# Second attention layer: who lowers and who masks the second block's score banks

## The chip, the cores and the metric

The program runs on one core of a Trainium2 chip. A core has five engines that run side by side and meet only at semaphores: TensorE (PE in the rows, its weight loads PEld), VectorE (DVE), ScalarE (ACT), GpSimd (POOL) and SyncE (SP, which only issues transfers here). The metric is the device time of one execution in microseconds (us).

## What is computed

Input is `x` of 32 sequences by 256 tokens by 128 features in fp32. Four layers follow one another, each with a layer norm ahead of it and a residual around it:

```python
x = x + _L0_attn_a_ref(_layernorm(x), W_qkva, gamma)      # gated scan
x = x + _L0_ffn_ref(_layernorm(x), ...)                   # 8 experts, top 2
x = x + _L0_attn_b_ref(_layernorm(x), wq, wk, wv, wo)     # linear attention, 16 heads of 8
x = x + _L0_ffn_ref(_layernorm(x), ...)
```

The change touches the third one only. Its core, for one sequence, with q = elu(x wq) + 1 and k = elu(x wk) + 1, is a causal sum:

```python
S_kv = S_kv + jnp.einsum('bhd,bhe->bhde', kt, vt)
z = z + kt
num = jnp.einsum('bhd,bhde->bhe', qt, S_kv)
den = jnp.einsum('bhd,bhd->bh', qt, z)[..., None] + EPS      # out = num / den, then @ wo
```

q and k are positive, so every score q·k is positive too.

## The kernel before

The 64 tiles of 128 tokens lie in SBUF for the whole run, in two halves of 32 tiles. Each layer goes over both halves; the second attention layer, `layer_b(h)`, does one sequence (256 tokens, two blocks of 128) in a step, 16 steps in a half, 32 in all. In the time line below half 0 lies at 389 to 551 us and half 1 at 572 to 742 us; between and behind them `gates` computes the expert logits of that half, and behind the second half the experts of the last layer follow.

The causal sum of a sequence is computed as masked scores. Inside a block the scores of all key tokens against all query tokens are computed by TensorE (`score`, L725), the ones above the diagonal are set to zero, and the result is multiplied with the values (`weigh`, L748). Between the blocks a state is used (`states`, L692, and the last matmul of `weigh` in the second block, L752).

The scores of a block fill four banks of PSUM, banks 3 to 6, one for each group of 32 features (four heads). A group is a matmul on 32 of the array's rows. The groups go in pairs: pair 0 is banks 3 and 4, pair 1 is banks 5 and 6. Both blocks use the same four banks, so a block's scores of a pair can be written only when the other block's scores of that pair have been masked. Masking copies from PSUM to SBUF (`scores`, which lives in `t_rows`) and is done in one of two ways:

- VectorE multiplies a pair (128x1024 elements) with the 0/1 matrix `causal` (L1415). TensorE then has nothing to do beyond the scores.
- TensorE first adds a very negative number above the diagonal to each bank (L732: a bf16 matmul of `ident_b` with `not_causal`, one for each bank, on all 128 rows of the array), and ScalarE then takes Relu of the pair (L1023). This is called lowering here.

Before the change three of the four pairs of a step go the first way and one, the second block's pair 1, the second.

Nothing is scheduled by a planner: each engine runs its own list in the order in which the code is written, and 32 steps are the same but for the first, the last, and what the halves add to VectorE: in half 0 statistics of other tiles (steps 0 to 3 and 8 to 15) and one chain of small operations behind step 3 (`scale_b`); in half 1, behind each of the steps 0 to 5, a piece of the routing of the first half's tokens (`route_first` to `route_steps`). GpSimd works beside it: in half 0 it gathers expert rows and adds them with tensor operations, in half 1 it scatters rows. The order of one step is in `step` of each engine. On TensorE: `project` the next sequence (L674, L679), `turn_reciprocals` (L708), score block 1, `weigh` block 0, `turn_keys` (L687), `weigh` block 1 (with L752), `states` (L692), `denominators` (L698), `turn` (L665), `back` (L759), score block 0 of the next sequence. On VectorE: mask block 0 pairs 0 and 1, `add` (L1443), mask block 1 pair 0, `features` (L1398), `key_sums` (L1405), `query_sums` (L1410), `divide` (L1438), statistics (L1186), `reciprocals` (L1423, L1425), `states` (L1431). On ScalarE: `norm` (L971), the exponential (L983, L985), `values` (L991), `turned_reciprocals` (L1018), mask block 1 pair 1 (L1023), `split_queries` (L1000), `turned_keys` (L1007), `turned_copy` (L978), `spread_reciprocals` (L1012).

Of the kernel before, what the change touches and what calls it, by code (L numbers as in the profile page):

```python
# [22 lines left out]
ACT = mybir.ActivationFunctionType  # L23
# [35 lines left out]
def is_at(step, n):  # L59
    return isinstance(step, int) and step == n  # L60


def wait(eng, sem, value):

    if not isinstance(value, int) or value > 0:
        eng.wait_ge(sem, value)


def build_hybrid(nc, x_in, w_qkva, gamma, b_wq, b_wk, b_wv, b_wo, norm_w, gate_w, w1, b1, w2, b2, x_out):
# [26 lines left out]
    with ExitStack() as ctx:  # L96
# [3 lines left out]
        def sem(name):  # L100
            return ctx.enter_context(nc.semaphore(name))

        ps = ctx.enter_context(nc.psum_tensor("ps", [P, 8, 512], F32))
# [175 lines left out]
        b_scored = sem("b_scored")  # L279
        b_masked_dve = sem("b_masked_dve")  # L280
        b_masked_act = sem("b_masked_act")
# [23 lines left out]
        def scores_of(h):  # L305

            return t_rows[:, h, :, :].rearrange("p (t g k) d -> p t g k d", t=2, g=4)
# [197 lines left out]
        def _(pe):  # L505
# [148 lines left out]
            def layer_b(h):  # L654

                scores = scores_of(h)
                n0 = h * B_STEPS
# [53 lines left out]
                def score(n, b, blk, pair):  # L711
                    if blk == 0:
                        pe.wait_ge(b_queries_split, n0 + n + 1)
                        if pair == 0:
                            wait(pe, b_masked_dve, 3 * (n0 + n))
                        else:
                            wait(pe, b_masked_act, n0 + n)
                    else:
                        pe.wait_ge(b_masked_dve, 3 * (n0 + n) + 1 + pair)
                    by_act = blk == 1 and pair == 1  # L720
                    for g in (2 * pair, 2 * pair + 1):
                        rows = slice(32 * g, 32 * g + 32)
                        tokens = slice(blk * P, (blk + 1) * P)
                        bank = ps[:, 3 + g, :].rearrange("p (k i) -> p k i", k=4)
                        last = nc.tensor.matmul(bank, qk[rows, b, 1, tokens], qx[rows, b, :, tokens], start=True,  # L725
                                                stop=not by_act, tile_position=(32 * g, 0), skip_group_check=True)
                        if not by_act:
                            last.then_inc(b_scored, 1)
                    if by_act:
                        for g in (2 * pair, 2 * pair + 1):  # L730
                            bank = ps[:, 3 + g, :].rearrange("p (k i) -> p k i", k=4)
                            nc.tensor.matmul(bank, ident_b[:, :],  # L732
                                             not_causal[:, :].rearrange("p (a i) -> p a i", a=1).to_broadcast([P, 4, P]),
                                             start=False, stop=True, skip_group_check=True).then_inc(b_scored, 1)

                def weigh(n, b, blk):
                    pe.wait_ge(b_masked_dve, 3 * (n0 + n) + 2 + blk)
                    out = ps[:, 7, blk * P:(blk + 1) * P]
                    if blk == 0:
                        wait(pe, b_divided, n0 + n)  # L740
                        wait(pe, b_added, n0 + n)
                    else:
                        pe.wait_ge(b_masked_act, n0 + n + 1)
                        pe.wait_ge(b_states_masked, n0 + n + 1)
                    for k in range(4):
                        for g in range(4):
                            q = slice(32 * g, 32 * g + 32)
                            last = nc.tensor.matmul(out[q, :], vx[:, b, blk, k * P + g * 32:k * P + g * 32 + 32],  # L748
                                                    scores[:, blk, g, k, :], start=(k == 0), stop=(k == 3 and blk == 0),
                                                    tile_position=(0, 32 * g), skip_group_check=True)  # L750
                    if blk == 1:
                        last = nc.tensor.matmul(out, state[:, b, 0:P], qk[:, b, 0, P:2 * P], start=False, stop=True,  # L752
                                                skip_group_check=True)
                    last.then_inc(b_weighed, 1)
# [64 lines left out]
        def _(act):  # L819
# [142 lines left out]
            def layer_b(h):  # L962

                scores = scores_of(h)
                n0 = h * B_STEPS

                def norm(m, b):
                    wait(act, b_turned, n0 + m - 1)
                    for t in range(2):
                        tile = h * HT + 2 * m + t  # L970
                        last = nc.scalar.activation(b_xn[:, b, t, :], tile_of(x, tile), ACT.Identity,  # L971
                                                    bias=n_bias[:, bass.ds(tile, 1)], scale=n_scale[:, bass.ds(tile, 1)])
                    last.then_inc(b_normed, 1)
# [6 lines left out]
                def exponential_of(m):  # L980
                    act.wait_ge(b_qk_projected, n0 + m + 1)
                    wait(act, b_features, n0 + m)
                    nc.scalar.activation(b_exp[:, :], ps[:, 1, :], ACT.Relu, scale=-1.0).then_inc(b_negated, 1)  # L983
                    act.wait_ge(b_negated, n0 + m + 1)
                    nc.scalar.activation(b_exp[:, :], b_exp[:, :], ACT.Exp, scale=-1.0).then_inc(b_exponential, 1)  # L985
# [31 lines left out]
                    wait(act, b_divided, n0 + m - 1)  # L1017
                    nc.scalar.copy(recT[:, b, :], ps[:, 0, 0:S]).then_inc(b_rec_copied, 1)  # L1018

                def mask(n):  # L1020
                    act.wait_ge(b_scored, 8 * (n0 + n) + 8)
                    wait(act, b_weighed, 2 * (n0 + n))
                    nc.scalar.activation(scores[:, 1, 2:4, :, :].rearrange("p g k i -> p (g k i)"),  # L1023
                                         ps[:, 5:7, :].rearrange("p g i -> p (g i)"), ACT.Relu).then_inc(b_masked_act, 1)

                def step(n, b):
                    more = not isinstance(n, int) or n + 1 < B_STEPS
                    further = not isinstance(n, int) or n + 2 < B_STEPS
                    if further:
                        norm(n + 2, b)  # L1030
                    if more:
                        exponential_of(n + 1)
                        values(n + 1, 1 - b)
                    turned_reciprocals(n, b)
                    mask(n)
                    if more:
                        split_queries(n + 1, 1 - b, (0, 1))
                        turned_keys(n + 1)
                        split_queries(n + 1, 1 - b, (2, 3))
                    if further:  # L1040
                        turned_copy(n + 2)
                    if more:
                        spread_reciprocals(n + 1)
# [37 lines left out]
        def _(dve):  # L1081
# [306 lines left out]
            def layer_b(h):  # L1388

                scores = scores_of(h)  # L1390
                n0 = h * B_STEPS
# [20 lines left out]
                def mask(n, blk, pair):  # L1412
                    dve.wait_ge(b_scored, 8 * (n0 + n) + 4 * blk + 2 * pair + 2)
                    wait(dve, b_weighed, 2 * (n0 + n) + blk - 1)
                    nc.vector.tensor_tensor(scores[:, blk, 2 * pair:2 * pair + 2, :, :].rearrange("p g k i -> p (g k) i"),  # L1415
                                            ps[:, 3 + 2 * pair:5 + 2 * pair, :].rearrange("p g (k i) -> p (g k) i", k=4),
                                            causal[:, :].rearrange("p (a i) -> p a i", a=1).to_broadcast([P, 8, P]),
                                            ALU.mult).then_inc(b_masked_dve, 1)
# [32 lines left out]
                def step(n, b):  # L1451
                    more = not isinstance(n, int) or n + 1 < B_STEPS
                    mask(n, 0, 0)
                    mask(n, 0, 1)
                    if not is_at(n, 0):
                        add(n - 1)
                    mask(n, 1, 0)
                    if more:
                        features(n + 1, 1 - b)
                        key_sums(n + 1, 1 - b)  # L1460
                        query_sums(n + 1, 1 - b)
                    divide(n, b)
                    if not is_at(n, 0):
                        batch_stats(n - 1)
                    if more:
                        reciprocals(n + 1)
                        states(n + 1, 1 - b)
# [85 lines left out]
```

## Time and profile before

| | us |
|---|---|
| median of 3 runs (1048.28 to 1051.25) | 1050.75 |
| the profiled execution, its own time | 1052.74 |
| its span, first to last instruction | 1050.6 |
| TensorE busy | 797.3 (76%) |
| VectorE busy | 545.4 (52%) |
| ScalarE busy | 572.3 (54%) |
| GpSimd busy | 577.9 (55%) |

The busy shares are means over very different stages. For this change only the two stretches of the second attention layer count, and in them who waits for whom inside a step. A row of the time line merges instructions of one line that follow one another; its first two numbers are the start and the time from the first start to the last end, and "x8" is how many records it holds. An fp32 matmul leaves two records.

### The profile page before, as it was taken

What the parts mean: (1) busy time and instruction counts of PE and PEld (TensorE: products, weight loads), DVE (VectorE), ACT (ScalarE), POOL (GpSimd) and SP (SyncE); (2) the same over time, 40 slices, a digit from 0 to 9 for tenths busy, and PEclk for the clock granted to TensorE, in tenths of its full rate; (3) what the DMA queues carried; (4) which work ended last, traced back from release to release, by engine and by line L of the source; (5) the groups of instructions that cost most, each with busy time, mean ns of one, the idle gap of its engine ahead of it and who ended that gap; (6) DMA issues with size and microseconds to landing.
All of it is one profiled execution on the core that took longest, in us unless ns stands there. A gap on an engine that the chain in (4) does not pass through costs nothing. (4 is left out here: it accounts for less than half of the span.)

```text
span 1050.6 us, 22789 instructions
## 1 busy us (share of the span) xinstructions
PE 797.3 (76%) x6381; PEld 567.2 (54%) x6382; DVE 545.4 (52%) x1414; ACT 572.3 (54%) x1465; POOL 577.9 (55%) x617
## 2 busy tenths in 40 slices
PE   0955861999999849899986899999769999993000
PEld 0533431887788736565654555665457878882000
DVE  6685774111112757789874777777451121145122
ACT  0335531887788636466636655665458868872000
POOL 5402777776277777789200005773027756775774
PEclk9977965899999959899997999999569999997555
DMA  9900112455465412110000001111015545655222
GB/s 267 380 32 13 53 52 74 151 167 170 128 174 167 124 31 54 53 40 0 0 1 1 2 2 37 52 50 58 1 49 170 169 148 163 176 166 151 72 72 75
DMA packets 77432, 98.38 MB, mean 94 GB/s; under 512 B 14104, under 2 KB 65200, under 8 KB 76080
## 3 DMA queue, kind: packets, MB, share of 16 engines
q1 hardware_dynamic: 57952, 60.84, 18.5%
q0 software_dynamic: 16384, 33.59, 10.8%
q10 hardware_dynamic: 3024, 3.09, 1.0%
q8 instruction: 33, 0.54, 0.2%
q14 instruction: 39, 0.32, 0.1%
HBM read 45.04 MB, written 52.43 MB: 93 GB/s over the span
## 5 line engine op out<-in xcount | busy, mean ns | idle before, releaser
L458 POOL DMA_INDIRECT tok_rows<-t_rows,slot x256 | 249.5, 975 | 318.7 <-DVE slot L1319 241.6
L469 POOL DMA_INDIRECT got<-exp_rows,slot x256 | 246.1, 961 | 118.9 <-issue 76.8
L1340 DVE TENSOR_TENSOR o_sb<-ps,b_all 128x256 f32<-128x256 f32 x160 | 68.0, 425 | 279.8 <-PE ps L640 158.4
L640 PE MATMUL ps<-w2T,hT 128*128 x1280 | 183.4, 287 | 26.9 <-DVE o_sb L1340 14.3
L640 PEld LDWEIGHTS ps<-w2T,hT 128*128 128x128 f32 x1280 | 158.7, 193 | 72.9 <-issue 70.6
L630 PE MATMUL ps<-tT,w1s 128*128 128x256 f32 x640 | 168.6, 387 | 4.1 <-ACT tT L932 1.9
L950 ACT ACTIVATE hT<-ps,w1s 128x256 f32<-128x256 f32 x320 | 133.2, 467 | 5.7 <-PE ps L630 5.6
L1415 DVE TENSOR_TENSOR t_rows<-ps,causal 128x1024 f32<-128x1024 f32 x96 | 114.5, 1221 | 23.4 <-PE ps L725 21.9
L630 PEld LDWEIGHTS ps<-tT,w1s 128*128 128x128 f32 x640 | 111.2, 194 | 14.0 <-issue 2.9
L725 PE MATMUL ps<-qx,qk 32*128 32x512 f32 x512 | 104.3, 662 | 11.4 <-DVE t_rows L1415 11.3
L935 ACT COPY w1s<-w1T 128x258 f32 x160 | 65.2, 408 | 53.6 <-issue 53.1
L1379 DVE SCALAR_TENSOR_TENSOR x<-got,prob,x 128x128 f32<-128x128 f32 x160 | 45.8, 348 | 62.4 <-DMA got<-exp_rows,slot 61.5
L932 ACT COPY tT<-ps 128x256 f32<-128x256 f32 x160 | 59.1, 369 | 31.5 <-PE ps L622 25.6
L748 PE MATMUL ps<-t_rows,vx 128*32 128x128 f32 x2048 | 74.7, 291 | 0.0
L622 PE MATMUL ps<-ident,ts 128*128 128x128 f32 x320 | 62.1, 279 | 14.7 <-DMA ts<-tok_rows 13.9
L748 PEld LDWEIGHTS ps<-t_rows,vx 128*32 128x32 f32 x2048 | 57.0, 117 | 19.8 <-DVE t_rows L1415 9.9
L1023 ACT ACTIVATE t_rows<-ps 128x1024 f32<-128x1024 f32 x32 | 32.8, 1024 | 59.1 <-PE ps L732 59.1
L1186 DVE BATCH_NORM_STATS2 stats<-x 128x6 f32<-128x128 f32 (+1 forms) x256 | 56.9, 281 | 11.1 <-DMA x<-in_L_attn_a_x 9.0
L940 ACT ACTIVATE x<-x,res_bias,res_scale (+1 forms) x128 | 62.5, 488 | 0.0
L1000 ACT ACTIVATE qx<-qk,head_pick 128x256 f32<-128x256 f32 x128 | 57.8, 502 | 1.6 <-DVE qk L1398 1.6
L725 PEld LDWEIGHTS ps<-qx,qk 32*128 32x128 f32 x512 | 29.0, 186 | 40.9 <-DVE t_rows L1415 33.1
L576 PE MATMUL ps<-ident,t_rows 128*128 128x128 f32 x128 | 27.9, 366 | 30.5 <-DVE t_rows L1182 30.2
(178 smaller groups left out, 1132.8 us busy)
## 6 DMA issues: line engine op xcount, KB each, us to landing
ts<-tok_rows SPq DMA_DIRECT2D x160, 128.0 KB
exp_rows<-o_sb SPq DMA_DIRECT2D x160, 128.0 KB
tok_rows<-got SPq DMA_DIRECT2D x10, 1024.0 KB, 11.4
tok_rows<-t_rows,slot POOLq DMA_INDIRECT x256, 2.2
got<-exp_rows,slot POOLq DMA_INDIRECT x256
out_x<-x SPq DMA_DIRECT2D x8, 512.0 KB, 3.3
got<-in_L_ffn_w ACTq DMA_DIRECT2D x1, 1024.0 KB, 13.2
b_all<-in_L_ffn_b ACTq DMA_DIRECT2D x1, 512.0 KB, 6.0
```

The costliest lines, as they stand in the source:

```text
L458: pool.indirect_dma_start(tok_rows[h], bass.IndirectOffsetOnAxis(ap=slot[:, k, h, t:t + 1], axis=0), t_rows[:, h, t, :], None).then_inc(sc ...
L469: pool.indirect_dma_start(got[:, k, t, :], None, exp_rows[h], bass.IndirectOffsetOnAxis(ap=slot[:, k, h, t:t + 1], axis=0)).then_inc(gathe ...
L622: last = nc.tensor.transpose(ps[:, k % 2, s * P:(s + 1) * P], ts[:, k, s, :], ident[:, :])
L630: last = nc.tensor.matmul(ps[:, 2 + b, c * SLOTS:(c + 1) * SLOTS], w1s[:, b, c * P:(c + 1) * P], tT[:, b, :], start=True, stop=True)
L640: last = nc.tensor.matmul(ps[:, 4 + b, s * P:(s + 1) * P], hT[:, b, c, s * P:(s + 1) * P], tile_of(w2T, e * HC + c), start=(c == 0), stop= ...
L725: last = nc.tensor.matmul(bank, qk[rows, b, 1, tokens], qx[rows, b, :, tokens], start=True, stop=not by_act, tile_position=(32 * g, 0), sk ...
L748: last = nc.tensor.matmul(out[q, :], vx[:, b, blk, k * P + g * 32:k * P + g * 32 + 32], scores[:, blk, g, k, :], start=(k == 0), stop=(k = ...
L935: nc.scalar.copy(w1s[:, b, :], tile_of(w1T, e)).then_inc(e_w1_copied, 1)
L940: nc.scalar.activation(tile_of(x, t), tile_of(x, t), ACT.Identity, bias=res_bias[:, bass.ds(t, 1)], scale=res_scale[:, bass.ds(t, 1)]).the ...
L950: last = nc.scalar.activation(hT[:, b, c, :], ps[:, 2 + b, c * SLOTS:(c + 1) * SLOTS], ACT.Gelu, bias=w1s[:, b, HID + c:HID + c + 1])
L1340: nc.vector.tensor_tensor(o_sb[:, k, :, :], ps[:, 4 + k % 2, 0:SLOTS].rearrange("p (s d) -> p s d", d=D), b2_all[:, bass.ds(e, 1), :].to_b ...
L1415: nc.vector.tensor_tensor(scores[:, blk, 2 * pair:2 * pair + 2, :, :].rearrange("p g k i -> p (g k) i"), ps[:, 3 + 2 * pair:5 + 2 * pair, ...
```

## The change

The second block's pair 0 goes the second way too. TensorE lowers it right behind its scores, ScalarE masks it with a Relu of its own (two Relus in a row, `mask(n, 0)` and `mask(n, 1)`), and VectorE's mask of it goes. The counts on which the engines wait are changed to fit: `b_masked_dve` counts two masks a step, `b_masked_act` two as well, and block 0's scores of the next sequence wait for ScalarE's masks of both pairs.

```diff
                 def score(n, b, blk, pair):
                     if blk == 0:
                         pe.wait_ge(b_queries_split, n0 + n + 1)
-                        if pair == 0:
-                            wait(pe, b_masked_dve, 3 * (n0 + n))
-                        else:
-                            wait(pe, b_masked_act, n0 + n)
+                        wait(pe, b_masked_act, 2 * (n0 + n) - 1 + pair)
                     else:
-                        pe.wait_ge(b_masked_dve, 3 * (n0 + n) + 1 + pair)
-                    by_act = blk == 1 and pair == 1
+                        pe.wait_ge(b_masked_dve, 2 * (n0 + n) + 1 + pair)
+                    by_act = blk == 1
...
-                def mask(n):
-                    act.wait_ge(b_scored, 8 * (n0 + n) + 8)
+                def mask(n, pair):
+                    act.wait_ge(b_scored, 8 * (n0 + n) + 6 + 2 * pair)
                     wait(act, b_weighed, 2 * (n0 + n))
-                    nc.scalar.activation(scores[:, 1, 2:4, :, :].rearrange("p g k i -> p (g k i)"),
-                                         ps[:, 5:7, :].rearrange("p g i -> p (g i)"), ACT.Relu).then_inc(b_masked_act, 1)
+                    nc.scalar.activation(scores[:, 1, 2 * pair:2 * pair + 2, :, :].rearrange("p g k i -> p (g k i)"),
+                                         ps[:, 3 + 2 * pair:5 + 2 * pair, :].rearrange("p g i -> p (g i)"), ACT.Relu
+                                         ).then_inc(b_masked_act, 1)
...
                     turned_reciprocals(n, b)
-                    mask(n)
+                    mask(n, 0)
+                    mask(n, 1)
...
                     if not is_at(n, 0):
                         add(n - 1)
-                    mask(n, 1, 0)
                     if more:
                         features(n + 1, 1 - b)
```

On TensorE, in any step, from the turned reciprocals to the first block's values. Before, both pairs' scores stand in one row and one lowering follows:

```order
L708 MATMUL ps<-ident,recx 128x128 x2
L725 MATMUL ps<-qx,qk 128x512 x4
L732 MATMUL ps<-not_causal,ident_b 128x512 x2
L748 MATMUL ps<-t_rows,vx 32x128 x16
L687 MATMUL ps<-ident,qk 128x128
```

The same place in the changed kernel (three line numbers lower from here on: L722 is `score`, L729 the lowering, L745 `weigh`):

```order
L708 MATMUL ps<-ident,recx 128x128 x2
L722 MATMUL ps<-qx,qk 128x512 x2
L729 MATMUL ps<-not_causal,ident_b 128x512 x2
L722 MATMUL ps<-qx,qk 128x512 x2
L729 MATMUL ps<-not_causal,ident_b 128x512 x2
L745 MATMUL ps<-t_rows,vx 32x128 x16
L687 MATMUL ps<-ident,qk 128x128
```

The first pair's lowering now stands between the two pairs of scores, and the two pairs no longer follow each other directly.

On VectorE, in the second step of half 0, from the masks of block 0 to the query sums, before:

```order
L1415 TENSOR_TENSOR t_rows<-ps,causal 128x1024 x2
L1443 TENSOR_TENSOR x<-x,ps 128x256
L1415 TENSOR_TENSOR t_rows<-ps,causal 128x1024
L1398 SCALAR_TENSOR_TENSOR qk<-ps,b_exp 128x512
L1405 SCALAR_TENSOR_TENSOR zc<-one_row,qk 128x256
L1410 TENSOR_TENSOR qz<-zc,qk 128x256
L1438 TENSOR_TENSOR yq<-ps,yq 128x256
```

and in the changed kernel (one line number lower):

```order
L1414 TENSOR_TENSOR t_rows<-ps,causal 128x1024 x2
L1442 TENSOR_TENSOR x<-x,ps 128x256
L1397 SCALAR_TENSOR_TENSOR qk<-ps,b_exp 128x512
L1404 SCALAR_TENSOR_TENSOR zc<-one_row,qk 128x256
L1409 TENSOR_TENSOR qz<-zc,qk 128x256
L1437 TENSOR_TENSOR yq<-ps,yq 128x256
```

The features, key sums and query sums of the next sequence move up by one mask. On ScalarE nothing but the mask itself changes: one Relu of 128x1024 becomes two in a row at the same place.

## Rows read from the trace of the kernel before

**Rows 1.** Windows: busy us of PE, PEld, DVE, ACT, POOL; granted clock, DMA.

```profile
442.00:544.00 102.00, 100.05 (x1124) 61.76 (x1116) 86.83 (x168) 62.23 (x152) 56.70 (x51) 1.00 0.05 13
643.00:735.00 92.00, 91.02 (x1046) 56.77 (x1038) 68.87 (x130) 57.82 (x141) 58.21 (x60) 1.00 0.16 53
...
436.00:442.00 6.00, 6.00 (x57) 2.91 (x59) 3.21 (x5) 2.47 (x6) 4.53 (x5) 0.50 0.19 55
```

**Rows 2.** Waits, 385 to 745 us: waiting <- waited for, us, times, longest.

```profile
ACT t_rows L1023 <- PE ps L732: 59.1, 32, 6.5
DVE yq L1438 <- PE ps L752: 42.4, 28, 4.2
PEld ps L725 <- DVE t_rows L1415: 33.1, 40, 3.7
...
PEld ps L698 <- DVE qz L1410: 1.7, 4, 0.6
```

**Rows 3.** Time line, one middle step: start, us, what, idle before.

```profile
522.33 2.36 DVE L1415 TENSOR_TENSOR t_rows<-ps,causal 128x1024 f32<-128x1024 f32 x2 [0.18 <-PE ps L725]
...
523.84 2.03 PE L725 MATMUL ps<-qx,qk 32*128 32x512 f32 x8
...
524.74 0.30 PEld L725 LDWEIGHTS ps<-qx,qk 32*128 32x128 f32 x4 [0.61 <-DVE t_rows L1415]
...
525.04 1.23 DVE L1415 TENSOR_TENSOR t_rows<-ps,causal 128x1024 f32<-128x1024 f32 x1
...
525.80 0.61 PE L732 MATMUL ps<-not_causal,ident_b 128*128 128x512 bf16 x2
...
526.34 1.08 PE L748 MATMUL ps<-t_rows,vx 128*32 128x128 f32 x32
526.45 1.02 ACT L1023 ACTIVATE t_rows<-ps 128x1024 f32<-128x1024 f32 x1 [1.31 <-PE ps L732]
...
527.61 1.08 PE L748 MATMUL ps<-t_rows,vx 128*32 128x128 f32 x32
...
529.14 0.42 DVE L1438 TENSOR_TENSOR yq<-ps,yq 128x256 f32<-128x256 f32 x1 [1.10 <-PE ps L752]
```

**Rows 4.** Groups by form, 520 to 542 us, the lowering.

```profile
L732 PE MATMUL ps<-not_causal,ident_b 128*128 128x512 bf16 x4 | 1.2, 384 | 0.0
```

**Rows 5.** Time line of PE, first two steps of half 0.

```profile
394.87 1.14 PE L725 MATMUL ps<-qx,qk 32*128 32x512 f32 x8
395.94 0.60 PE L732 MATMUL ps<-not_causal,ident_b 128*128 128x512 bf16 x2
396.48 1.08 PE L748 MATMUL ps<-t_rows,vx 128*32 128x128 f32 x32
397.94 0.33 PE L687 MATMUL ps<-ident,qk 128*128 128x128 f32 x1 [0.39 <-DVE qk L1398]
...
403.72 1.95 PE L725 MATMUL ps<-qx,qk 32*128 32x512 f32 x8
...
406.13 1.08 PE L748 MATMUL ps<-t_rows,vx 128*32 128x128 f32 x32
```

**Rows 6.** Time line of PE, the step behind `scale_b` in half 0.

```profile
434.87 3.21 PE L725 MATMUL ps<-qx,qk 32*128 32x512 f32 x8 [3.44 <-DVE t_rows L1415]
...
438.97 1.94 PE L748 MATMUL ps<-t_rows,vx 128*32 128x128 f32 x32
```

**Rows 7.** Time line of PE and DVE, a step with routing, half 1.

```profile
592.61 2.26 PE L725 MATMUL ps<-qx,qk 32*128 32x512 f32 x8 [0.73 <-DVE t_rows L1415]
...
595.34 1.08 PE L748 MATMUL ps<-t_rows,vx 128*32 128x128 f32 x32
...
598.15 0.42 DVE L1438 TENSOR_TENSOR yq<-ps,yq 128x256 f32<-128x256 f32 x1 [1.21 <-PE ps L752]
```

**Rows 8.** Time line of POOL, behind the layer.

```profile
718.24 0.96 POOL L458 DMA_INDIRECT tok_rows<-t_rows,slot  x1 [0.30 <-issue]
778.47 0.96 POOL L458 DMA_INDIRECT tok_rows<-t_rows,slot  x1 [59.27 <-DVE slot L1319]
```

More of the change, by code:

```diff
@@ L736, in weigh @@
                 def weigh(n, b, blk):
-                    pe.wait_ge(b_masked_dve, 3 * (n0 + n) + 2 + blk)
                     out = ps[:, 7, blk * P:(blk + 1) * P]
                     if blk == 0:
+                        pe.wait_ge(b_masked_dve, 2 * (n0 + n) + 2)
                         wait(pe, b_divided, n0 + n)
@@ L742, in weigh @@
                     else:
-                        pe.wait_ge(b_masked_act, n0 + n + 1)
+                        pe.wait_ge(b_masked_act, 2 * (n0 + n) + 2)
                         pe.wait_ge(b_states_masked, n0 + n + 1)
```

## The prediction

> **What bounds the kernel now.** I read first the windows, then the waits, then the time line of single steps.
>
> In both stretches of the second attention layer the windows show TensorE busy for practically the whole time, at a granted clock of 1.00 (2.4 GHz), while VectorE is busy for 85% and 75% of it, ScalarE for 61% and 63% [rows 1]. So a step lasts as long as TensorE's own list, plus what TensorE waits for. The waits say what that is: TensorE's weight loads of the scores wait 33.1 us in 40 places for VectorE's masks, and its denominators only 1.7 us in 4 places for VectorE's query sums. VectorE in its turn waits 42.4 us in 28 places for the end of the second block's `weigh` before it divides, and ScalarE 59.1 us for the lowering [rows 2]. Both helpers are early almost everywhere.
>
> One wait is TensorE's in every ordinary step: 0.61 us before the second block's pair 1, for VectorE's mask of the first block's pair 1 [rows 3]. It looks like free room for the new lowering. The reader is to check that with the distances in the same rows. Pair 0's scores begin at 523.84, pair 1's at 524.74, 0.90 later. From the begin of pair 1 to the lowering behind it it is 1.06 (524.74 to 525.80), and from there to the next matmul of another kind 0.54 (525.80 to 526.34) [rows 3]. A pair therefore needs 1.06 from its begin until a lowering can follow, and pair 1 begins before pair 0 has used its own 1.06. The wait is covered by pair 0's own scores; TensorE isn't really free in it. The step without any wait shows the same from the other side: there both pairs together take 1.07 (394.87 to 395.94), since the four groups lie on different rows of the array and run at once [rows 5].
>
> **What is added on TensorE.** Per step two lowering matmuls, between the pairs. New order: pair 0 1.06, lowering 0.54, pair 1 1.06, lowering 0.54, together 3.20 from pair 0's begin to `weigh`'s. VectorE's mask for pair 1 is done by 0.90 and pair 1 now begins at 1.60, so that wait is gone in every step whose pair 0 doesn't itself wait longer than now. What it costs is 3.20 less what the same distance is now:
>
> - 16 middle steps: 523.84 to 526.34 is 2.50 [rows 3], so 0.70 each, 11.2 us. In four of them (those beside GpSimd's tensor operations) TensorE now also waits for the query sums, 1.7 us in all [rows 2]; these come 1.23 earlier without the mask before them, so this goes back: 9.5 us.
> - 6 steps like the second of half 0, where the masks come a little earlier: 403.72 to 406.13 is 2.41 [rows 5], 0.79 each, 4.7 us.
> - The first step of each half, with no wait at all: 394.87 to 396.48 is 1.61, so 1.59; but the 0.39 that `turn_keys` waits there for the features [rows 5] goes, as the features no longer stand behind a mask. 1.20 each, 2.4 us.
> - 5 steps in which pair 0 waits for a late mask at full clock (three with routing, the last of each half): 592.61 to 595.34 is 2.73 [rows 7], 0.47 each, 2.4 us.
> - 3 such steps that run into a stretch at half clock (1.2 GHz; one is 434.87 to 438.97, with 0.50 granted in its window, after TensorE had stood 3.44 us [rows 1, 6]). I take twice the 0.47 of the full clock: 0.94 each, 2.8 us.
>
> Sum: 9.5 + 4.7 + 2.4 + 2.4 + 2.8 = 21.8 us over 32 steps, 0.68 a step.
>
> The trace doesn't show a lowering with scores behind it. From below: the two lowering records take 0.61 together and one alone 384 ns [rows 3, 4], so the second adds 0.22 and two need at least 0.45 of the array. With 0.45 in place of 0.54 the sum is 2.9 us less: 19. From above: if pair 1's weights are loaded only when the lowering's record has ended (0.61) and take their own 0.30 [rows 3], it is 0.91 in place of 0.54, and the sum is 11.8 more: 34. I take 0.54, the distance to the matmul behind a lowering now, a change of tile shape too. Below nothing it can't go: the instructions stand in one list and lengthen it, and the only wait that they could fill is counted above.
>
> The Trainium skill (TensorEngine Tiling (Array Packing), Key Properties) says that a change of the tiling mode drains TensorE. The change puts two more such changes into each step. Read as "the next kind starts when the last record has ended", the lowering would cost 0.61 in place of 0.54 and the whole about 1075. The rows show a drain or something shorter, and can't tell the two apart.
>
> **What is removed on VectorE.** One mask of 1.23 us a step [rows 3], 39 us of busy time, of which TensorE gets back only the 1.7 and 0.8 us above: VectorE's next work after the query sums, `divide`, begins when TensorE's `weigh` ends, in the middle steps (1.10 idle before it) and in the routing steps as well (1.21) [rows 3, 7].
>
> **What is added on ScalarE.** One Relu of 1.02, 33 us. It begins 0.65 after the lowering (525.80 to 526.45) [rows 3]. The first would run from 1.71 to 2.73 after pair 0's begin, the second from 3.31 to 4.33, and `weigh` of block 1 would be due at 3.20 + 1.27 (526.34 to 527.61) = 4.47. The Relu ends 0.14 before it, exactly as now (527.47 against 527.61). Behind the waiting masks stand `split_queries` and `turned_keys`; they move with the second Relu by the same 0.70 as TensorE does, so nobody waits longer for them. The new wait of block 0's scores for ScalarE's mask of pair 0 ends half a step earlier.
>
> **Behind the layer.** The end of each half is a serial chain, VectorE's statistics and `gates`, so each lost us is lost at the end. GpSimd can't absorb it: it is done with the first half's scatter at 719 us and waits 59.27 for the slots of the second [rows 8].
>
> The profiled execution took 1052.74, so the same one would take 1074.5. It lies 2.0 above the median of the runs; against that median, 1050.75 + 21.8 = **1072.6 us**, 2.1% slower.
>
> **Rivals.**
> - *The lowering fits the wait.* If it could begin 0.36 after pair 0's begin it would be over at 0.90 and cost nothing; in the middle steps only the 1.7 us of query sums would be left, as a gain, against 3 us in the first steps. About 1051, not slower. For it: the 0.61 of idle. Against: 1.06 from a pair's begin to its lowering, in rows at both places. It decides only if the lowering is ready by 0.36; 4%.
> - *VectorE sets the pace of the slow steps.* Four beside GpSimd and six with routing or `scale_b`, each 1.23 back: 12.3, less the 1.7 counted, 1062. For it: VectorE is 85% busy, and these are the long steps. Against: it idles before `divide` even there. 5%. The Trainium skill (the same page, PSUM Bottleneck) advises to share the emptying of PSUM between ScalarE and VectorE, which speaks for the change only if this rival holds.
> - *ScalarE becomes the bound.* If its first Relu starts so late that the second queues behind it, up to 1.02 - 0.14 = 0.88 more a step, 28 us: 1101. Against: the two lowerings lie 1.60 apart, more than one Relu. 3%.
> - *The changes of tile shape are dear*, the upper bound above: about 1080 to 1085. 13%.
> - The forecast, 1067 to 1079, 75%.
>
> **How the numbers follow.** A change under 0.3% (3.2 us) can't be told from none. Slower gets the forecast, the dear changes, ScalarE, VectorE's rival: 96%, of which I take 1 off for what I haven't seen; the fitting lowering is shared, 3% within 0.3%, 2% faster. The range reaches down to 1064 (nearly VectorE's case; also the lower bound and stretches at half clock that fall away) and up to 1081 for the dear changes.
>
> **What would show it right or wrong.** Right: in a middle step, 1.06 from pair 0's scores to the first lowering, 1.6 to pair 1's, 3.20 to `weigh`; steps of 9.3 us become 10.0; TensorE's waits for VectorE's masks (33.1 us) shrink to the routing steps; VectorE's idle before `divide` grows to about 3. Wrong: a wait of `weigh` for ScalarE's Relu, a step of 9.3 still, or pair 1 beginning later than 1.8 after pair 0.

## The result and the profile after

| | before | changed |
|---|---|---|
| median, us | 1051.0 (4 runs, 1048.28 to 1052.19) | 1072.0 (4 runs, 1069.07 to 1076.81) |
| ratio of the runs | | 1.0208, 95% interval 1.0164 to 1.0252 |
| span of the profiled execution | 1050.6 | 1071.5 |
| VectorE busy | 545.4 | 505.7 |
| ScalarE busy | 572.3 | 605.2 |
| TensorE busy | 797.3 | 819.3 |

The change makes the kernel 2.1% slower; the interval lies clear of no change and takes in 2%. VectorE lost 40 us of work, ScalarE gained 33, TensorE 22, and the time followed TensorE.

The windows of the changed kernel, in the middle of both halves (columns as in [rows 1]):

```profile
453.00:551.00 98.00, 98.00 (x1082) 58.46 (x1084) 67.39 (x144) 69.85 (x154) 48.81 (x44) 1.00 0.03 8
678.00:755.00 77.00, 77.00 (x855) 45.67 (x854) 44.64 (x92) 55.39 (x122) 44.60 (x46) 1.00 0.16 52
```

TensorE has no gap left at all; VectorE's share fell from 85 and 75% to 69 and 58%. The waits, as in [rows 2], from 385 to 770 us:

```profile
DVE yq L1437 <- PE ps L749: 106.0, 32, 5.9
ACT t_rows L1020 <- PE ps L729: 51.3, 64, 4.8
...
PEld ps L722 <- DVE t_rows L1414: 13.9, 11, 3.9
```

TensorE's waits for VectorE's masks fell from 33.1 us in 40 places to 13.9 in 11: 11.0 of it where VectorE routes or scales, 1.2 in the last step of each half, and three of 0.17 in middle steps. There is no row any more for a wait for the query sums. VectorE waits for `weigh` 106.0 us in place of 42.4. So one engine's wait was taken away and the time still grew: the wait had been covered. The time line of a middle step says by what, beside [rows 3]:

```profile
533.71 1.13 PE L722 MATMUL ps<-qx,qk 32*128 32x512 f32 x4
...
534.77 0.61 PE L729 MATMUL ps<-not_causal,ident_b 128*128 128x512 bf16 x2
...
535.31 1.13 PE L722 MATMUL ps<-qx,qk 32*128 32x512 f32 x4
535.42 1.02 ACT L1020 ACTIVATE t_rows<-ps 128x1024 f32<-128x1024 f32 x1 [0.41 <-PE ps L729]
...
536.37 0.61 PE L729 MATMUL ps<-not_causal,ident_b 128*128 128x512 bf16 x2
...
536.91 1.08 PE L745 MATMUL ps<-t_rows,vx 128*32 128x128 f32 x32
537.01 1.02 ACT L1020 ACTIVATE t_rows<-ps 128x1024 f32<-128x1024 f32 x1 [0.57 <-PE ps L729]
...
538.18 1.08 PE L745 MATMUL ps<-t_rows,vx 128*32 128x128 f32 x32
...
539.71 0.42 DVE L1437 TENSOR_TENSOR yq<-ps,yq 128x256 f32<-128x256 f32 x1 [3.03 <-PE ps L749]
...
543.69 1.13 PE L722 MATMUL ps<-qx,qk 32*128 32x512 f32 x4
```

From the begin of pair 0: 1.06 to its lowering, 1.60 to pair 1, 2.66 to the second lowering, 3.20 to `weigh`, against 2.50 before. The second Relu ends at 538.03 and `weigh` of block 1 starts at 538.18, so ScalarE costs nothing new. The step is 9.98 long (533.71 to 543.69).

**Where the 20.9 us of span came from.** I divided each profiled execution at three marks on VectorE: its first features of the layer, the small copy that settles the statistics behind the layer's second half (L1090 here, L1091 before), and the copy of the expert logits behind the `gates` that follow.

| profiled execution | up to the layer | the layer | settled to logits | behind |
|---|---|---|---|---|
| before | 386.2 | 355.9 | 22.8 | 285.7 |
| changed | 388.4 | 377.7 | 18.8 | 286.6 |
| difference | +2.2 | +21.8 | -4.0 | +0.9 |

The layer grew by 21.8, and the gates behind it, whose instructions the change doesn't touch, shrank by 4.0. That part was not in the forecast. The windows of that stretch, before and changed:

```profile
742.10:764.90 22.80, 16.77 (x112) 11.02 (x112) 10.36 (x49) 11.82 (x32) 0.00 (x0) 0.51 0.00 1
```

```profile
766.10:784.90 18.80, 12.48 (x112) 8.14 (x112) 10.31 (x49) 11.38 (x32) 0.00 (x0) 0.82 0.00 1
```

The same 112 matmul records kept TensorE busy for 16.77 us at a granted clock of 0.51 and for 12.48 at 0.82; VectorE worked as long as before (10.36 and 10.31), ScalarE nearly so (11.82 and 11.38). Inside the layer the clock went the other way, in the steps that wait for routing. The changed kernel's third step of half 1:

```profile
617.44 1.13 PE L722 MATMUL ps<-qx,qk 32*128 32x512 f32 x4 [1.66 <-DVE t_rows L1414]
618.50 0.61 PE L729 MATMUL ps<-not_causal,ident_b 128*128 128x512 bf16 x2
619.04 1.91 PE L722 MATMUL ps<-qx,qk 32*128 32x512 f32 x4
620.88 1.03 PE L729 MATMUL ps<-not_causal,ident_b 128*128 128x512 bf16 x2
621.84 1.94 PE L745 MATMUL ps<-t_rows,vx 128*32 128x128 f32 x32
...
624.11 1.94 PE L745 MATMUL ps<-t_rows,vx 128*32 128x128 f32 x32
```

After 1.66 us of standing still, the second pair, its lowering and the values of both blocks run at half speed: 1.91 for a pair instead of 1.13, 1.94 for the values instead of 1.08. The windows from this step's first scores to the next step's, and the same two for the third step from there, before and changed:

```profile
603.85:616.15 12.30, 11.35 (x109) 6.63 (x109) 8.22 (x17) 4.99 (x11) 0.00 (x0) 0.86 0.01 1
638.49:649.60 11.11, 11.10 (x107) 6.42 (x108) 8.10 (x17) 5.12 (x11) 8.62 (x9) 0.85 0.16 53
```

```profile
617.44:631.82 14.38, 13.44 (x111) 7.34 (x112) 7.09 (x16) 6.02 (x12) 0.00 (x0) 0.76 0.00 1
655.47:668.57 13.10, 13.10 (x110) 7.23 (x110) 6.88 (x16) 6.14 (x12) 10.05 (x11) 0.74 0.16 53
```

Each took 2.0 to 2.1 us more, at a granted clock 0.10 to 0.11 lower, where 0.94 had been forecast.

The layer's own end went the other way again. From the last step's turned reciprocals to the settling, before and changed:

```profile
731.84:742.09 10.25, 7.86 (x86) 4.63 (x82) 5.46 (x10) 1.40 (x2) 0.00 (x0) 0.83 0.00 0
756.66:766.07 9.41, 6.92 (x88) 3.47 (x84) 4.33 (x10) 2.42 (x3) 0.00 (x0) 1.00 0.01 3
```

It is 0.84 us shorter in the changed kernel, at 1.00 granted instead of 0.83, although a lowering is added in it.

### The profile page after: what moved, and what is told of

Same layout as the page of the kernel before. It is cut to its first block and busy times, and to the rows that moved or that the text cites. A ratio compares the mean times of both kernels' runs of the same rounds, so it can differ in the third digit from the quotient of the medians.

```text
span 1071.5 us, 22901 instructions
## 1 busy us (share of the span) xinstructions
PE 819.3 (76%) x6445; PEld 569.6 (53%) x6446; DVE 505.7 (47%) x1382; ACT 605.2 (56%) x1497; POOL 576.6 (54%) x617
## 5 line engine op out<-in xcount | busy, mean ns | idle before, releaser
L722 PE MATMUL ps<-qx,qk 32*128 32x512 f32 x512 | 113.8, 668 | 11.6 <-DVE t_rows L1414 11.6
L1020 ACT ACTIVATE t_rows<-ps 128x1024 f32<-128x1024 f32 x64 | 65.6, 1024 | 51.3 <-PE ps L729 51.3
L1414 DVE TENSOR_TENSOR t_rows<-ps,causal 128x1024 f32<-128x1024 f32 x64 | 75.3, 1219 | 19.3 <-PE ps L722 18.5
L745 PE MATMUL ps<-t_rows,vx 128*32 128x128 f32 x2048 | 73.2, 286 | 0.2
L745 PEld LDWEIGHTS ps<-t_rows,vx 128*32 128x32 f32 x2048 | 54.9, 114 | 20.0 <-issue 15.5
L1437 DVE TENSOR_TENSOR yq<-ps,yq 128x256 f32<-128x256 f32 x32 | 13.6, 425 | 106.0 <-PE ps L749 106.0
L622 PEld LDWEIGHTS ps<-ident,ts 128*128 128x128 f32 x320 | 41.2, 145 | 17.8 <-issue 16.0
```

The lines of the kernel that those rows point to most:

```text
L622: last = nc.tensor.transpose(ps[:, k % 2, s * P:(s + 1) * P], ts[:, k, s, :], ident[:, :])
L1020: nc.scalar.activation(scores[:, 1, 2 * pair:2 * pair + 2, :, :].rearrange("p g k i -> p (g k i)"), ps[:, 3 + 2 * pair:5 + 2 * pair, :].re ...
```

## The experiments

Theory: TensorE's list bounds the layer, and the cost is the lowering that stands between the two pairs, so that the second pair neither overlaps with the first nor starts behind VectorE's mask. Rivals: the lowering itself is free and the loss comes from ScalarE or the new waits; VectorE sets the pace of the slow steps. The profiles of all runs, divided at the same marks:

| profiled execution | the layer | settled to logits | span |
|---|---|---|---|
| before | 355.9 | 22.8 | 1050.6 |
| before, again | 355.2 | 22.8 | 1049.6 |
| changed | 377.7 | 18.8 | 1071.5 |
| changed, again | 377.6 | 18.8 | 1067.3 |
| pairs together | 379.2 | 22.8 | 1072.2 |
| lowering alone | 380.5 | 18.8 | 1070.4 |
| Relu alone | 350.2 | 18.5 | 1042.5 |
| before, `back` later | 348.3 | 22.8 | 1046.4 |
| changed, `back` later | 380.7 | 18.8 | 1074.0 |

**The changed kernel again.**

> The changed kernel once more, nothing edited. Theory (TensorE's own list is longer): about 1072 us again, steps of 9.97 us in the middle, and the two routing steps that cost 2.0 us more than before (steps 2 and 5 of half 1) again run in a stretch at half clock of 6.8 us where before it was 3.4. If that length is chance, they are nearer to 0.9 us more than before in this profile and the layer is 2 us shorter.

1071.74 us (1069.0 to 1074.33), ratio 1.0195 (1.0148 to 1.0242). The layer again 377.6, middle steps 9.97 and 10.00. The two routing steps again 14.37 and 13.05 us long:

```profile
613.20:627.60 14.40, 13.44 (x111) 7.40 (x112) 7.12 (x16) 6.02 (x12) 0.00 (x0) 0.76 0.00 1
651.30:664.30 13.00, 13.00 (x111) 6.90 (x111) 6.85 (x16) 6.15 (x12) 9.95 (x11) 0.74 0.15 50
```

The lower clock in these two steps came back, in two profiles of two.

**The kernel before again.**

> The kernel before once more, for a second profile. Theory: TensorE's clock in the gates behind the layer's second half is what made that part 4.0 us shorter in the changed kernel (22.80 us from the last settling to the logits before, 18.83 after, in both its profiles); if it belongs to the kernel and not to the run, this profile shows 22.8 again, at half clock throughout. If it is chance of the run, 18.8. The layer itself 336 us from the first to the last step.

1052.08 us, ratio 0.9995 (0.9971 to 1.0018). The layer took 355.2 us against 355.9; between the turned reciprocals of its first and its last step lie 337.0 us (337.3 in the first profile), where 336 had been expected. Its gates again took 22.8 us, at half clock throughout:

```profile
741.10:763.90 22.80, 16.77 (x112) 11.02 (x112) 10.35 (x49) 11.83 (x32) 0.00 (x0) 0.51 0.00 1
```

So the 4.0 us that the changed kernel gets back there came in two profiles of two against two of two. What in the layer's end decides it stays open; I made no run for it.

**The lowering alone.** The kernel before, with pair 0 lowered too; VectorE still masks it.

```diff
-                    by_act = blk == 1 and pair == 1
+                    by_act = blk == 1
```

> The kernel before with TensorE's half of the change alone: pair 0 of block 1 is lowered too, VectorE still masks it. Theory: the whole cost is here, 0.70 in a middle step; and VectorE's refund (1.7 us of waits for the query sums, 0.8 in the first steps) is missing: 1073 to 1077 us. Rival (the lowering fits TensorE's wait, and the loss comes from ScalarE or from the new waits): 1051 us.

1072.29 us (1071.36 to 1073.36), ratio 1.0191 (1.0146 to 1.0236). A middle step of this kernel:

```profile
534.44 1.13 PE L725 MATMUL ps<-qx,qk 32*128 32x512 f32 x4
535.50 0.61 PE L732 MATMUL ps<-not_causal,ident_b 128*128 128x512 bf16 x2
536.04 1.13 PE L725 MATMUL ps<-qx,qk 32*128 32x512 f32 x4
...
537.10 0.60 PE L732 MATMUL ps<-not_causal,ident_b 128*128 128x512 bf16 x2
537.63 1.08 PE L748 MATMUL ps<-t_rows,vx 128*32 128x128 f32 x32
```

1.06, 1.60, 2.66, 3.19: the changed kernel's distances, with ScalarE's one Relu and its waits as before. The whole cost is TensorE's. The median lies just below the 1073 to 1077 expected. The layer is 2.8 us longer than the changed one's, as VectorE's refund is missing: TensorE waits 2.1 us in two places for the query sums, and the two steps in which it does took 11.90 and 10.76 us in place of 9.97. The medians can't tell that much apart (1072.29 against 1071.74), the layer's length in the profiles can. The layer's end took 9.45 us at 1.00 granted here, with VectorE's mask still in it, so the 0.84 saved there is mostly the clock's and not the missing mask's.

**The Relu alone.** The changed kernel without the new lowering. Pair 0 of block 1 then keeps its scores above the diagonal.

```diff
-                    by_act = blk == 1
+                    by_act = blk == 1 and pair == 1
```

> The changed kernel without the new lowering: ScalarE takes Relu of pair 0 as it stands, so that pair's scores above the diagonal stay in the sum. TensorE's list is that of the kernel before. Theory: steps of 9.28 and 9.37 us as before, 9.3 beside GpSimd too, 2 to 3 us less than before in all, 1048 us. Rival (VectorE sets the pace of ten slow steps): 12 us less, 1039 us. Rival (ScalarE's second Relu costs): above 1053 us.

1046.4 us against 1053.18 measured beside it, ratio 0.9947 (0.9921 to 0.9974). That is 6.8 us less; the forecast of 2 to 3 lies at the interval's upper end (0.9974 is 2.7 us less) and was too small. The profile shows 5.0 to 5.7 us less in the layer and 4.3 less in the gates, where this kernel too has the higher clock (0.82). In the layer the four steps beside GpSimd's tensor operations went from 9.62, 9.85, 9.97 and 9.85 to 9.28, 9.30, 9.37 and 9.42, 1.9 us together; 1.4 lay between the halves, in the stretch from the first half's last step to the second's first, at 0.79 granted instead of 0.76, 1.3 in the layer's end, at 1.00 instead of 0.83, and the first steps gave 0.3. Routing steps stayed within 0.1 of before (10.30, 14.05, 9.08, 10.73, 13.55 between their turned reciprocals), so the rival of VectorE's pace falls: it wanted 1.23 in each of them. ScalarE's second Relu cost nothing. So taking VectorE's mask away was worth a few us at most by itself, and part of that is the clock's.

**Pairs together.** The changed kernel with all four lowerings behind both pairs.

```diff
-                    if by_act:
-                        for g in (2 * pair, 2 * pair + 1):
+                    if by_act and pair == 1:
+                        for g in range(4):
```

> The changed kernel with another order on TensorE: block 1's scores of pair 0 and of pair 1, then all four lowerings. Theory: pair 1 begins 0.90 after pair 0 again and the lowerings 1.06 later (1.96), weigh 2.9 after pair 0 instead of 3.19. But ScalarE gets its first bank pair only at 2.6 and its two Relus of 1.02 queue up to 4.65, so weigh of block 1 waits for ScalarE: 4.79 after pair 0 instead of 4.47. About 0.3 more in a middle step, 0.55 in steps with a late mask, about 1082 us. Rival (only the serial second pair costs, ScalarE is free): 0.26 less a step, 1064 us.

1074.77 us, ratio 1.0216 (1.0164 to 1.0268). The middle step:

```profile
530.37 2.03 PE L722 MATMUL ps<-qx,qk 32*128 32x512 f32 x8
...
532.34 1.04 PE L729 MATMUL ps<-not_causal,ident_b 128*128 128x512 bf16 x4
532.98 1.94 ACT L1020 ACTIVATE t_rows<-ps 128x1024 f32<-128x1024 f32 x2 [1.31 <-PE ps L729]
...
533.30 1.08 PE L745 MATMUL ps<-t_rows,vx 128*32 128x128 f32 x32
...
534.97 0.81 PEld L745 LDWEIGHTS ps<-t_rows,vx 128*32 128x32 f32 x32 [0.52 <-ACT t_rows L1020]
```

`weigh` of block 0 indeed starts 2.93 after pair 0, 0.27 earlier than in the changed kernel: that much of a middle step's 0.70 is the price of keeping the two pairs apart, 0.16 of it their lost overlap (1.06 - 0.90). The other 0.43 is the two matmuls more on TensorE's list. `weigh` of block 1 waits for ScalarE and starts at 4.60 instead of 4.47. The middle step is 10.11 to 10.24 in half 1, 0.14 to 0.24 more, and up to 10.33 in half 0; expected were 0.32 more. The mechanism held and the rival (1064) fell, but my sum of 1082 was too high: two Relus in a row take 1.94, not 2.04, the first steps were faster (both pairs together, nothing to wait for), and a stretch at half clock fell differently, so that one routing step ran at full clock:

```profile
614.30:626.20 11.90, 10.11 (x110) 6.05 (x111) 7.35 (x17) 5.63 (x13) 0.00 (x0) 1.00 0.01 1
```

That is the step which took 14.38 at 0.76 in the changed kernel; here it took 11.64. The step before it paid for a part of that: it took 13.18 at 0.87 granted instead of 11.70 at 1.00. The two together took 24.8 us instead of 26.1. What ScalarE's bound is worth shows here: when the lowerings stand next to each other, two Relus of one engine do become the late ones.

**`back` later.** One move on TensorE, in the kernel before and in the changed one.

```diff
-                    back(n, b)
                     if more:
                         score(n + 1, 1 - b, 0, 0)
                         score(n + 1, 1 - b, 0, 1)
+                    back(n, b)
```

> The kernel before with one move on TensorE: the output projection of a sequence (back, 0.54 us) stands behind block 0's scores of the next one instead of before them. Theory (the wait for VectorE's mask of pair 1 is real time only as far as pair 0 doesn't cover it, and other work can fill it): masks of block 0 start 0.54 earlier against TensorE's list, pair 1 follows pair 0 after 0.36 instead of 0.90, and a middle step falls from 9.28 to about 8.75 where VectorE has no extra statistics, to 9.1 where it has; routing steps as before. About 8 us less than before, 1043 to 1045 us. Rival (the list's length alone counts, as it is no shorter): no change, 1051 to 1053 us.

> The changed kernel with the same move. Theory: it has no wait for VectorE's masks left in a middle step, its two pairs can't overlap with a lowering between them, so there is nothing to fill: 9.97 us a step and 1072 us as without the move. Rival (the masks still hold TensorE up somewhere): 3 us less or more.

On the kernel before: 1045.37 us against 1052.13 measured beside it, ratio 0.9937 (0.9911 to 0.9963), 6.8 us less where about 8 had been expected. The layer lost 7 to 8 us. A middle step:

```profile
677.76 1.59 PE L725 MATMUL ps<-qx,qk 32*128 32x512 f32 x8
...
678.22 0.30 PEld L725 LDWEIGHTS ps<-qx,qk 32*128 32x128 f32 x4 [0.16 <-DVE t_rows L1415]
...
679.28 0.60 PE L732 MATMUL ps<-not_causal,ident_b 128*128 128x512 bf16 x2
679.82 1.08 PE L748 MATMUL ps<-t_rows,vx 128*32 128x128 f32 x32
```

Pair 1 follows 0.46 behind pair 0 instead of 0.90, `weigh` comes at 2.06 instead of 2.50, and the step is 8.85 or 8.89 instead of 9.28 or 9.37. I had expected 0.36 and 8.75. Beside GpSimd's tensor operations the steps stayed at 9.86 to 10.08, where I had expected 9.1 (before: 9.62 to 9.97): there VectorE is the bound. Beside GpSimd its query sums take 1.32 us instead of 0.42 and its key sums 1.33 instead of 0.69, and TensorE waits 2.8 us in four places for the query sums. One routing step, expected as before, took 15.08 us at 0.77 granted instead of 13.55 at 0.87. The wait of 0.61 was thus real time after all, but only for work that stands ahead of the two pairs and lets VectorE's masks come earlier; not for work between them.

On the changed kernel: 1074.08 us, ratio 1.0216 (1.0163 to 1.0269), middle steps 9.97 as without the move. Nothing was left to fill, as expected. The layer was 3.0 us longer in the profile: from the turned reciprocals of the first half's last step to those of the second half's first lie 46.8 us instead of 42.2, at 0.64 granted instead of 0.81, and the first steps and the layer's end gave 1.5 back. In this profile the step of 13.10 us above took 11.58, with the same instructions in it:

```profile
659.40:671.30 11.90, 11.40 (x109) 6.49 (x109) 7.22 (x16) 6.00 (x12) 8.99 (x9) 0.86 0.15 50
```

0.86 granted instead of 0.74 makes 1.5 us: how long such a step takes follows the clock. But the step before it took 13.91 us at 0.88 instead of 12.45 at 1.00, and the two together 25.5 as in the changed kernel. The half clock moved from one step into its neighbour, and the loss stayed.

Of all kernels that compute the reference the kernel before with `back` moved is the fastest, ahead of both.

## Why the prediction was right, point by point

Forecast 1072.6 in 1064 to 1081, measured 1072.0. The mechanism held in every middle step. Some terms of the sum missed in size, mostly by the clock, and nearly cancelled.

- *TensorE is the bound and its wait of 0.61 is covered by pair 0's scores.* Shown: the lowering alone costs the whole, and the wait's going buys nothing for work put behind pair 0. That `back` ahead of the pairs could be moved into it, for 0.4 us a step, is what the prediction's "TensorE isn't really free in it" leaves out.
- *1.06 + 0.54 + 1.06 + 0.54 = 3.20.* Measured 1.06, 0.54, 1.06, 0.54. The distance of a lowering to scores on 32 rows, which no row of before had, is that to the values behind it now. Of the Trainium skill's drain at a change of tiling mode (TensorEngine Tiling (Array Packing), Key Properties) the dearer reading, 0.61 for a lowering, didn't come about.
- *16 middle steps, 9.5 us.* Measured 8.5: 4.7 in half 1 (seven steps of 9.28 and 9.37 became 9.97 and 10.00), 3.8 in half 0. The refund beside GpSimd was larger: those four steps grew by 0.35, 0.12, 0.00 and 0.12, 0.6 together where 1.1 was expected.
- *6 steps with earlier masks, 4.7 us.* Measured 4.7.
- *The first steps, 2.4 us.* Measured 1.50 and 1.73, 3.2. In the second profile 1.19 and 1.38, 2.6; the difference is half clock at their begin.
- *Late masks at full clock, 0.47 each.* Measured 0.46, 0.41 and 0.42 for the three with routing.
- *The last step of each half, 0.47 each at full clock.* This missed. Up to `weigh` they grew by 0.45 and 0.29, but from the first half's last step to the second's first it was only 0.06 more (42.12 to 42.18, at 0.76 and 0.81 granted), and the layer's end was 0.84 less. Together -0.8 us where +0.9 was forecast, in both places at a higher granted clock, which the prediction had left as it was.
- *Three steps at half clock, 2.8 us.* This term of the sum failed in size: 0.96, 2.07 and 2.00, 5.0 us. I doubled the 0.47 and left how much of the step runs at half clock as it was; in the two routing steps it grew (granted clock 0.76 and 0.74 for 0.86 and 0.85).
- *Each lost us is lost at the end.* Not so for the part just behind the layer: the gates were 4.0 us shorter, by the clock, which no step of the prediction had. The changed span was 20.9 longer, as +2.2 us ahead of the layer (in the second profile -2.0) set most of that off. That the total came within 1 us owes something to these two cancelling.
- *The sum of 21.8.* The layer's own 21.8 is luck in part too. Measured are 8.5 + 4.7 + 3.2 + 1.3 - 0.8 + 5.0, and 0.2 less ahead of the first step, which gives the same sum but for rounding: the steps at half clock and the first steps took 3.0 us more than forecast, the middle steps and the ends of the halves 2.7 less. By the second profile of each kernel the layer grew by 22.4.
- *ScalarE at the same 0.14 ahead of `weigh`.* Measured 0.15. The lowering that ScalarE's mask needs on TensorE cost 24.6 us in the layer (380.5 against 355.9), nine times the 2.8 us that VectorE's mask gave back. The Trainium skill (TensorEngine Tiling (Array Packing), PSUM Bottleneck) advises to use both ScalarE and VectorE to empty PSUM; by the Relu alone that was worth a few us here, before the lowering is paid.

## What to carry to other kernels

A wait on the bounding engine is free room only if nothing that runs on that engine covers it: measure from the begin of the work ahead of the wait to the first instruction that needs its result, not the idle gap in the row. Work put between two matmul groups that overlap on different rows of the array costs their overlap as well as itself. Where a wait is covered in this way, move work from ahead of it to behind it, so that the awaited engine starts earlier: here that gained 6.8 us, as long as the awaited engine wasn't itself the bound.

## What the runs showed of the hardware

- Two pairs of 32-row fp32 scores take 1.07 together and 2.12 apart, and a lowering of 128 rows between them costs 0.54 whether values (32 columns) or scores (32 rows) follow. Two lowerings take 0.54 to the next kind, four in a row 0.96 (532.34 to 533.30 above). So two more cost 0.42, and about 0.12 of each 0.54 goes with the change of kind, an estimate from these rows.
- An untouched stretch changed by 4.0 us (22.8 to 18.8) with TensorE's granted clock (0.51 to 0.82), the same in each of two profiles of either kernel. Among the nine profiles it was 22.8 in four and 18.5 to 18.8 in five. The same instructions in one routing step took 13.10 at 0.74 and 11.58 at 0.86, while the step ahead of it changed the other way. A comparison of two kernels by their totals carries a few us of this; taken stretch by stretch it can be told apart.
- The runs of one kernel spread by 2 to 11 us (the lowering alone 1071.4 to 1073.4, the changed kernel 1069.0 to 1076.8, the kernel before 1045.3 to 1057.1), so effects of 2 to 3 us could only be read in the profiles.
